# Attention scores of two heads from 16-bit halves in three products, with the causal mask carried in the rows of the maxima

### Which function is being tuned?

```python
# causal
q, k, v = split_heads(layer_norm(x) @ w_qkv)
dots = einsum('bhqd,bhkd->bhqk', q, k) * 64 ** -0.5
mask = frame[:, None] >= frame[None, :]        # frame = arange(512) // 32
attn = softmax(where(mask, dots, -inf)); out = (attn @ v) @ w_out + b_out
# latent
lat = layer_norm(x); kv_input = concatenate([layer_norm(ctx), lat], axis=1)
q = lat @ Wq; k, v = split(kv_input @ Wkv)
attn = softmax(einsum('bhid,bhjd->bhij', q, k) * 64 ** -0.5); out = (attn @ v) @ Wout
```

### What was edited?

Queries and keys of a duo are kept as two 16-bit (f16) halves in the space of the f32 ones: ScalarE writes the high half from PSUM, VectorE then subtracts it from the PSUM value and writes the low half. Every score or dot product becomes three 16-bit ones (high x high, high x low, low x high). The mask products behind the causal dots go; instead the rows that carry the maxima get extra rows holding the mask value, and the "ones" weights of each key tile (`frames`) pick them. The mask products behind the scores stay. The projection's bank pair is freed by VectorE instead of ScalarE. In the nominal order the causal score items move from 0, 4, 8 to 0, 1.5, 6.6 of 12, and "den" and "settle" get places of their own. The layout of latent keys is 512 and 154 columns in each half.

```diff
+        frames = arena[:, 14336:].bitcast(BF16).rearrange("p (k c) -> p k c", k=T)
+        q_duo = qk[:, 0:3 * S].bitcast(F16).rearrange("p (n a s) -> p n a s", n=3, a=2)
+        k_duo = qk[:, 3 * S:6 * S + 3 * C].bitcast(F16).rearrange("p (n a s) -> p n a s", n=3, a=2)
...
-                across_put(n, span * k / items, "duo score", st, n, k)
+                across_put(n, (0.0, 1.5, 6.6)[k] if st is causal else span * k / items, "duo score", st, n, k)
...
-            across_put(n, last + 1.7, "den", st, n)
-            across_put(n, last + 1.8, "settle", st, n)
+            late_den = span + (2.41 if duos[min(n + 1, len(duos) - 1)][0] is latent else 2.81) + span
+            if n + 1 == len(duos):
+                late_den = last + 1.7
+            across_put(n, late_den, "den", st, n)
+            across_put(n, late_den + 0.01, "settle", st, n)
...
+                for t in range(T):
+                    for f in range(3):
+                        ins = dve.memset(peaks_x[0:32 * f + 32, t, 1:4:2, 2 + 3 * t + f], NEG)
...
+                    HALVES = ((0, 0), (0, 1), (1, 0))
...
                     def duo_score(st, n, item):
                         for e, (t, c0, k0, k1) in enumerate(st.score_packs[item]):
-                            for h in range(2):
-                                own = slice(64 * h, 64 * h + 64)
-                                mm = pe.matmul(banks[h][:, c0:c0 + k1 - k0], q[own, t * P:(t + 1) * P], keys[own, k0:k1],
-                                               start=(e == 0), stop=True, skip_group_check=True)
+                            for a, b in HALVES:
+                                for h in range(2):
+                                    own = slice(64 * h, 64 * h + 64)
+                                    mm = pe.matmul(banks[h][:, c0:c0 + k1 - k0], q[own, a, t * P:(t + 1) * P], keys[own, b, k0:k1],
+                                                   start=(e == 0 and (a, b) == (0, 0)), stop=True, skip_group_check=True)
...
                     def duo_dots(st, n, item):
+                            for a, b in HALVES:
+                                for h in range(2):
+                                    own = slice(64 * h, 64 * h + 64)
+                                    pe.matmul(banks[h][0:k1 - k * P, c0:c0 + q1 - q0], keys[own, a, k * P:k1], q[own, b, q0:q1],
+                                              start=(e == 0 and (a, b) == (0, 0)), stop=True, skip_group_check=True)
                             for h in range(2):
                                 own = slice(64 * h, 64 * h + 64)
-                                pe.matmul(banks[h][0:k1 - k * P, c0:c0 + q1 - q0], keys[own, k * P:k1], q[own, q0:q1],
-                                          start=(e == 0), stop=True, skip_group_check=True)
-                            for h in range(2):
-                                own = slice(64 * h, 64 * h + 64)
-                                mm = pe.matmul(banks[h][0:k1 - k * P, c0:c0 + q1 - q0], ones_of[own, 2 * h, 0:k1 - k * P], crests2[own, n % 2, q0:q1],
+                                ones_k = frames[own, k, :] if st is causal else ones_of[own, 2 * h, 0:k1 - k * P]
+                                mm = pe.matmul(banks[h][0:k1 - k * P, c0:c0 + q1 - q0], ones_k, crests2[own, n % 2, q0:q1],
                                                start=False, stop=True, skip_group_check=True)
-                        if st is causal:
-                            for k, c0, q0, q1 in st.dot_packs[item]:
-                                for h in range(2):
-                                    mm = pe.matmul(banks[h][:, c0:c0 + P], m_frame[:, :], ident_bf[:, :], start=False, stop=True, skip_group_check=True)
...
@@ block of ScalarE @@
                     def duo_project(st, n, piece):
-                        act.activation(q_duo[:, n % 3, :], bank[at][:, :], ACT.Copy, scale=Q_SCALE[st.name])
-                        act.activation(k_duo[:, n % 3, 0:S], bank[at + 1][:, :], ACT.Copy).then_inc(kept, 1)
+                        act.activation(q_duo[:, n % 3, 0, :], bank[at][:, :], ACT.Copy, scale=Q_SCALE[st.name]).then_inc(duo_high, 1)
+                        act.activation(k_duo[:, n % 3, 0, 0:S], bank[at + 1][:, :], ACT.Copy).then_inc(duo_high, 1)
...
@@ block of VectorE @@
+                    def duo_project(st, n, piece):
+                        at = 2 * (ring2["duo project", st.name, n, piece] % RING)
+                        high = sum(3 if duos[m][0] is latent else 2 for m in range(n)) + 2 * piece
+                        dve.wait_ge(duo_high, high + 1)
+                        if piece:
+                            dve.tensor_tensor(k_duo[:, n % 3, 1, S:S + C], bank[at][:, 0:C], k_duo[:, n % 3, 0, S:S + C], ALU.subtract).then_inc(duo_halved, 1)
+                            return
+                        dve.scalar_tensor_tensor(q_duo[:, n % 3, 1, :], bank[at][:, :], Q_SCALE[st.name], q_duo[:, n % 3, 0, :], ALU.mult, ALU.subtract)
+                        dve.wait_ge(duo_high, high + 2)
+                        dve.tensor_tensor(k_duo[:, n % 3, 1, 0:S], bank[at + 1][:, :], k_duo[:, n % 3, 0, 0:S], ALU.subtract).then_inc(duo_halved, 1)
```

More of the change, by code:

```diff
@@ L157, in decoder @@
         w_b = sb("w_b", [P, 6144])
-        arena = sb("arena", [P, 2 * T * (S + C) + 9216])
+        arena = sb("arena", [P, 14336 + 2 * P])
         v_arena = sb("v_arena", [P, 6144])
@@ L182, in decoder @@
         tri8 = sb("tri8", [P, E8, E8])
-        ones = sb("ones", [1, P])
         ones_of = sb("ones_of", [P, 4, P], BF16)
         ones_own = sb("ones_own", [P, P], BF16)
-        ones_f = sb("ones_f", [P, 64])
+        ones_f = sb("ones_f", [P, P])
+        ones = ones_f[0:1, :]
         neg100 = sb("neg100", [P, P], BF16)
@@ L224, in decoder @@
         qx, kp = part(qk, 0, [4, S]), part(qk, 4 * S, [2, S + C])
-        q_duo, k_duo = part(qk, 0, [3, S]), part(qk, 3 * S, [3, S + C])
+        frames = arena[:, 14336:].bitcast(BF16).rearrange("p (k c) -> p k c", k=T)
+        q_duo = qk[:, 0:3 * S].bitcast(F16).rearrange("p (n a s) -> p n a s", n=3, a=2)
+        k_duo = qk[:, 3 * S:6 * S + 3 * C].bitcast(F16).rearrange("p (n a s) -> p n a s", n=3, a=2)
         dense = [part(arena, 6144 * n, [2, 3072]) for n in range(2)]
@@ L281, in decoder @@
         consts_made, consts_step = sem("consts_made"), sem("consts_step")
+        frames_made, borders_made = sem("frames_made"), sem("borders_made")
         cols_loaded, out_stored = sem("cols_loaded"), sem("out_stored")
@@ L290, in decoder @@
         probs_ready = Count(sem("probs_ready"))
+        duo_projected, duo_high, duo_halved = sem("duo_projected"), sem("duo_high"), sem("duo_halved")
         duo_scored, duo_peaked, duo_split = sem("duo_scored"), sem("duo_peaked"), sem("duo_split")
@@ L571, in decoder @@
                 first, apart, lag = 2.4, 0.5, 0.6
-            for k in range(items):
+            packs = len(st.dot_packs)
+            for k in range(packs):
                 across_put(n + 1, first + k * apart, "duo dots", st, n, k)
                 across_put(n + 1, first + k * apart + lag, "duo sum", st, n, k)
-            last = span + first + (items - 1) * apart + lag
+            last = span + first + (packs - 1) * apart + lag
             across_put(n, last + 0.4, "take duo", st, n)
-            across_put(n, last + 1.7, "den", st, n)
-            across_put(n, last + 1.8, "settle", st, n)
+            late_den = span + (2.41 if duos[min(n + 1, len(duos) - 1)][0] is latent else 2.81) + span
[3 more added lines that the diff above has]
+            across_put(n, late_den + 0.01, "settle", st, n)
         for st in (causal, latent):
@@ L607, in decoder @@
         order += [what for _, what in sorted(across, key=lambda e: e[0])]
-        KEEPS = ("duo project", "normal", "duo value", "end a", "expert features")
+        KEEPS = ("normal", "duo value", "end a", "expert features")
         ring2, ring2_before, nth = {}, [], {}
         for what, *k in order[order.index(("border across", causal)):]:
-            kind = {"duo score": "score", "duo dots": "dots", "end b": "add", "expert logits": "add"}.get(what, "keep" if what in KEEPS else None)
+            kind = {"duo project": "halves", "duo score": "score", "duo dots": "dots", "end b": "add", "expert logits": "add"}.get(what, "keep" if what in KEEPS else None)
             if kind:
@@ L702, in _ @@
             def _(dve):
-                dve.memset(ones[:, :], 1.0)
                 dve.memset(ones_of[:, :, :], 0.0)
@@ L717, in _ @@
                 for r in range(4):
-                    dve.memset(ones_of[32 * r:32 * r + 32, r, :], 1.0)
-                    dve.memset(ones_own[32 * r:32 * r + 32, 32 * r:32 * r + C - P], 1.0)
+                    dve.memset(ones_of[32 * r:32 * r + 2, r, :], 1.0)
+                    dve.memset(ones_own[32 * r:32 * r + 2, 32 * r:32 * r + C - P], 1.0)
                 dve.wait_ge(consts_made, 13)
@@ L727, in _ @@
```

(52 more changed lines are left out.)

### What did one profiled run look like?

How to read it: one execution, slowest core, us unless ns; L and a number is a source line. 1 busy time by engine, 2 the same in 40 slices (tenths; PEclk the granted TensorE clock), 3 DMA queues, 4 the chain that set the end, 5 groups by cost and what they waited for, 6 DMA issues and landing times. The chain is left out here.

```text
span 2406.4 us, 30386 instructions
## 1 busy us (share of the span) xinstructions
PE 2145.5 (89%) x11620; PEld 919.4 (38%) x11620; DVE 1231.3 (51%) x2630; ACT 890.0 (37%) x1492; POOL 803.1 (33%) x837
## 2 busy tenths in 40 slices
PE   7987777999999999999879877779999999999898
PEld 2333444444433333325523334454444333333255
DVE  5644863445455444534546548634454554455344
ACT  3554433233334333332135544333333343333321
POOL 2320311233345554560023213112333455545600
PEclk7889788999999999999968997889999999999999
DMA  3000000100001000000030000001000010000000
GB/s 105 1 1 1 1 1 1 42 1 1 1 1 53 1 1 1 1 1 0 9 106 1 1 1 1 1 1 42 1 1 1 1 53 1 1 1 1 1 0 9
DMA packets 24389, 26.85 MB, mean 11 GB/s; under 512 B 2885, under 2 KB 20398, under 8 KB 23726
## 3 DMA queue, kind: packets, MB, share of 16 engines
q1 hardware_dynamic: 24238, 24.83, 3.4%
HBM read 23.77 MB, written 1.05 MB: 10 GB/s over the span
## 5 line engine op out<-in xcount | busy, mean ns | idle before, releaser
L1835 DVE TENSOR_REDUCE peaks<-psum 128x2 f32<-128x1024 f32 (+3 forms) x320 | 307.3, 969 | 560.6 <-PE psum L1279 373.4
L1505 ACT ACTIVATE arena<-psum 128x1024 f32<-128x1024 f32 (+2 forms) x288 | 280.5, 975 | 414.0 <-PE psum L1307 247.7
L1303 PE MATMUL psum<-qk 64*128 64x512 f32 (+4 forms) x1280 | 309.8, 561 | 7.5 <-DVE peaks L1835 6.1
L1330 PE MATMUL psum<-arena,v_arena 128*64 128x512 f32 (+4 forms) x1280 | 298.7, 553 | 0.8 <-ACT arena L1505 0.4
L1279 PE MATMUL psum<-qk 64*128 64x154 f32 (+4 forms) x1536 | 283.6, 467 | 2.4 <-ACT qk L1483 2.4
L1850 DVE RECIPROCAL hx<-psum 128x512 f32<-128x512 f32 x64 | 214.6, 3354 | 103.5 <-PE psum L1344 103.4
L2154 POOL TENSOR_TENSOR arena<-arena 128x1024 f32<-128x1024 f32 x96 | 225.5, 2348 | 112.8 <-ACT arena L1505 112.2
L2163 POOL TENSOR_TENSOR o_arena<-o_arena,hx 128x512 f32<-128x512 f32 x64 | 81.1, 1267 | 446.8 <-DVE hx L1850 446.8
L1794 DVE TENSOR_REDUCE peaks<-psum 128x4 f32<-128x616 f32 (+2 forms) x160 | 150.3, 947 | 121.7 <-PE psum L962 61.3
L2128 POOL TENSOR_SCALAR arena<-arena,rden 128x128 f32<-128x128 f32 (+1 forms) x160 | 84.0, 525 | 309.3 <-DVE rden L1876 309.2
L1279 PEld LDWEIGHTS psum<-qk 64*128 64x128 f32 x1536 | 115.7, 186 | 136.8 <-issue 118.3
(11 more groups left out here) (295 smaller groups left out, 3287.8 us busy)
## 6 DMA issues: line engine op xcount, KB each, us to landing
w_b<-in_w_e SPq DMA_DIRECT2D x4, 1024.0 KB, 7.1
w_b<-in_w_qkv SPq DMA_DIRECT2D x2, 1536.0 KB, 9.8
w_a<-in_w_kv SPq DMA_DIRECT2D x2, 1024.0 KB, 5.9
x_t<-in_x_t SPq DMA_DIRECT2D x4, 256.0 KB, 3.0
x<-in_x SPq DMA_DIRECT2D x4, 256.0 KB
w_a<-in_w_kvl SPq DMA_DIRECT2D x2, 512.0 KB, 4.6
w_b<-in_w_o SPq DMA_DIRECT2D x2, 512.0 KB, 10.6
w_a<-in_w_ql SPq DMA_DIRECT2D x2, 512.0 KB, 3.7
```

Of the source, the lines that this page charges most:

```text
L1303: pe.matmul(banks[h][0:k1 - k * P, c0:c0 + q1 - q0], keys[own, k * P:k1], q[own, q0:q1], start=(e == 0), stop=True, skip_group_check=True)
L1330: mm = pe.matmul(sums_bank[64 * h:64 * h + 64, q0:q1], v_wide[0:rows_, k, P * p + 64 * h:P * p + 64 * h + 64], dense[n % 2][0:rows_, h, at ...
L1505: act.activation(dense[n % 2][0:rows_, :, c0:c1], psum[0:rows_, at:at + 2, 0:c1 - c0], ACT.Exp).then_inc(duo_exp, 1)
L1835: ins = dve.tensor_reduce(dst, src, AXX, ALU.max, negate=True)
```

### How long did it take before?

| | value |
|---|---|
| median of 3 runs | 2420.05 us (2416.73 to 2432.71) |
| profiled execution | 2408.01 us, span 2406.4 us |
| TensorE (PE) busy | 2145.5 us, 89% |
| VectorE (DVE) busy | 1231.3 us, 51% |
| ScalarE (ACT) busy | 890.0 us, 37% |
| GpSimd (POOL) busy | 803.1 us, 33% |
| f32 matmuls of scores, L1279 | 283.6 us, 1536 records |
| f32 matmuls of dots, L1303 | 309.8 us, 1280 records |
| ScalarE copy of q, 512 columns, L1482 | mean 597 ns, 64 times |
| VectorE reciprocal, 512 columns, L1850 | mean 3354 ns, 64 times |

### What happened to the run time?

Faster: a run takes 4.3% less time than it did.

The change brings the median from 2418.39 us (2407.78 to 2432.71, 4 runs) to 2316.19 us (2305.46 to 2324.14, 4 runs), 102 us less (before now counts a fourth run, of 2407.78 us). The ratio is 0.957, with a 95% interval of 0.951 to 0.963.

What follows compares the result with a forecast made beforehand. TensorE was taken to pace the duo stages: 32 latent duos x 2.3 + 32 causal x 1.7 = 128 us saved, less 20 us for VectorE, leaves about 108 us. Forecast 2312 us, 8 in 10 between 2270 and 2365.

Steps and rivals of the forecast that it cites:

- a 512-column pair of f32 products saves 0.23 to 0.32 us as three 16-bit pairs: Duo scores and dots on TensorE: three 16-bit pairs take 0.74 us, against 1.06 us (scores) and 0.97 us (dots) in f32.
- The short 154-column pairs: Latent duo products on TensorE: no saving counted, since weight loads rise from two to three a head.
- a causal duo saves 1.7 us: Causal duos on TensorE: 1.0 us from 1280 score and 1280 dot columns, 0.7 us from eight dropped mask products; 32 duos.
- a latent duo saves 2.3 us: Latent duos on TensorE: four 512-column score pairs and six dot pairs save about 2.3 us a duo, over 32 duos.
- VectorE's subtractions cost 0.3 us a duo: Duo stages: two or three added subtractions, some 0.6 us each, can stand behind the 3.35 us reciprocal; 20 us taken off.
- The rival of one 3.1 us wait for VectorE in every duo: All 64 duos: waits of 198 us less the 128 saved give 2490 us; slower by over 1% had 0.05.

### Why was the prediction right in its total, and where its terms missed?

The duo stages are the causal and the latent stage of both passes, from the first projection to the first expert matmul; their times are those of one profiled execution of each kernel. A plain duo is one with no projection of values, normalisation or end of a stage beside it, timed from one GpSimd scaling to the next.

**The cause of the outcome.** TensorE paced the duo stages (busy 226 of 239 us in the causal stretch and 379 of 391 us in the latent one), and the change takes work off it. With f32 products in the otherwise new kernel the duo stages took 1308.9 us; with three 16-bit products they took 1240.5 us. So the halves are worth 68.4 us of the 104.4 us by which the duo stages shrank (1344.9 to 1240.5 us). The mask in the rows of the maxima is worth 27.3 us and the new order 8.7 us. The forecast was 2312 us; the median is 2316 us.

**The forecast that a 512-column pair of f32 products saves 0.23 to 0.32 us as three 16-bit pairs.** Right: scores went from 1.06 to 0.76 us start to start, dots from 0.97 to 0.66 us. The step was worked out from one bf16 pair in the trace before. The short 154-column pairs, for which the forecast counted nothing, gain too: a group of them went from about 0.72 to about 0.51 us. The Trainium skill says in "TensorE: Matmul & The Clock Gate", section "Part 3: Packing small matmuls — row/col tiling", that several matmuls can run at once in different tiles of the array; the trace agrees: 512 columns at 2.4 GHz are 0.21 us, so six such records one after the other would take 1.28 us, and they took 0.76 us.

**The forecast that a causal duo saves 1.7 us, 1.0 us by the halves and 0.7 us by the mask products that go.** Too small for a plain duo: it saved 3.05 us (14.24 to 11.19). The parts are the order 0.78 us, the mask 0.77 us and the halves 1.50 us: the narrow products gained nearly as much for their columns as the wide ones (384 columns of dots went from 0.75 to 0.50 us start to start). The forecast had nothing for the order. TensorE used to wait 0.85 us in a plain causal duo for ScalarE's copy of the maxima, 13 times and 12.5 us a pass, because den stood right behind the crest; the new order puts other products in between. With the old order put back in the new kernel this wait returned (13.4 us a pass).

**The forecast that a latent duo saves 2.3 us.** The sum itself slipped: its four score pairs at 0.32 us and six dot pairs at 0.23 us come to 2.7 us. TensorE's busy time fell by 40.6 us over 16 latent duos, 2.5 us each. But the time fell by 1.95 us in a plain duo and by only 17.5 us in the stretch (15 us in the second pass), 1.1 us a duo. So the forecast was too small as work and too large as time. Two things are seen to take the difference.

1. GpSimd holds VectorE. The subtraction that completes the maxima is 0.2 us of work on 8 columns; when a GpSimd add had started just before, it ended only with the add, 2.2 us later, and TensorE stood 0.9 us for it. Before, the same subtraction never took over 0.20 us, since the add began behind it; the quicker TensorE moved the two on top of each other. With the add moved behind the maxima the plain latent duo took 19.46 us instead of 20.26, and the duo stages 14.4 us less. The Trainium skill says in "SBUF — State Buffer", section "Who interferes with whom", that a VectorE instruction with two SBUF inputs contends with a GpSimd instruction that reads SBUF; the trace agrees, 0.20 us against 2.21 us.
2. There are long waits for low halves, 9.7 us in the latent stretch of a pass and 5.2 us in the causal one. In one, TensorE stood 4.42 us behind four VectorE scalings that took 5.41 us beside three GpSimd operations. A causal duo of the same kind shows what it hangs on: where the old order put back kept GpSimd's adds away from the scalings, these took 1.47 us instead of 4.07, the wait was 0.65 us instead of 3.97, and the duo took 12.47 us instead of 16.75. No run did this for the waits of the latent stage.

TensorE after such a wait, in the kernel after (timeline), and the granted clock just behind it (the last three numbers of the row: clock, DMA share, GB/s):

```profile
737.55 0.85 PE L1279 MATMUL psum<-cn_t,w_a 128*128 128x154 f32 x2 [4.42 <-DVE qk L1863]
...
740.15 1.98 PE L1353 MATMUL psum<-arena,v_arena 128*64 128x512 f32 x4
```

```profile
737.50:741.50 4.00, 3.95 (x14) 1.23 (x14) 1.35 (x2) 1.32 (x2) 0.07 (x1) 0.50 0.01 4
```

The value products that take 1.08 us elsewhere took 1.98 us here: behind 4.4 us of idleness TensorE ran at a granted clock of 0.50, that is 1.2 of 2.4 GHz. A long wait is paid for twice.

The late places of den and settle are no third cause here. They made the latent stretch of the f32 kernel 7.2 us longer (398.4 against 391.2 us), but with the old places put back in the 16-bit kernel it took 377.5 and 374.1 us in the two passes, against 373.7 and 376.2 us.

**The forecast that VectorE's subtractions cost 0.3 us a duo, 20 us in all, because one can stand behind the reciprocal.** Too large for the work: with the subtractions cut to 2 columns in 26 of 32 duos the duo stages gained 7.5 us, and the plain duos changed by no more than 0.01 us. The subtractions that read PSUM took between 0.63 and 0.69 us with GpSimd at work beside them, and they fit in front of the next maxima. The waits for low halves, 15 us a pass, stayed at 11.8 us with the short subtractions: they come from the subtractions' place behind scalings that GpSimd holds up, which the forecast did not have. VectorE's busy time had risen by 175 us over the program; part of the rise is longer time under GpSimd's hold, for with the late add alone VectorE was busy 49 us less.

**The rival of one 3.1 us wait for VectorE in every duo, 2490 us.** That did not come: waits of about 3 us and more stayed with the first duo and the few that have a normalisation or expert logits on VectorE beside them.

So the total came out within 4 us in part by luck, as terms missed both ways: halves net of waits 68 us where 86 were forecast (106 less 20), mask 27 where 22 were, order 9 where none was.

**Open.** The duo stages shrank by 104 us, and the medians of before and after differ by 102. But against the before runs that went with the experiments (2409 us), the five experiments built on the new kernel are 6 to 12 us slower than their duo stages say, also the one with f32 products; the kernel before with the new order alone is so by 4 us. The change rewrites constants that the early stages use (rows of ones cut from 32 to 2), and the granted clock there differs from one profiled execution to the next (from 120 to 180 us of the span it was 0.65 to 0.97 in the eight, with no order by kernel); which of the two it is was not tried. The size of the whole gain is no surer than that: the median of before was 2418 us in one set of runs and 2409 us in another.

### What carries over to other kernels?

- Where TensorE paces a stage and f32 products of two heads share the array, three 16-bit products took about 0.7 of the time of the f32 one. Count the gain from start-to-start times, in the narrow products too.
- Before taking the gain at face value, look at which small VectorE operations now fall under a long GpSimd one: holding back one GpSimd add gave 14 us of duo-stage time.
- An engine's higher busy share is not a cost by itself. VectorE was busy 175 us more, and the length of its new subtractions cost 7.5 us; what counted was who stood in front of the operation that TensorE waited for.
- A change of order can gain in the plain duos and lose it in the few others: here 0.56 us in each plain causal duo, and 4.3 us back in the one with a normalisation.

### What did the runs show of the hardware that was not expected?

- In the kernel after, small VectorE operations with two inputs in SBUF that began under a running GpSimd add ended within 0.1 us of its end: the 8-column subtraction took 2.21 us instead of 0.20 us, and the minimum over the duo's maxima 1.2 us instead of 0.17 us (it took 0.96 us in most duos before). Scalings of f32 in SBUF (about 0.34 us alone) came to 2.5 us for one in the same way.
- Subtractions with one input in PSUM showed nothing of it: 0.67 to 0.68 us for 512 columns of keys in all 64 cases, 38 of which ran wholly under a GpSimd operation.
- Behind a wait of 4.4 us TensorE's granted clock was 0.50 for about 4 us.
